# Output sums over the pointwise result's plane, with a new order of the work between two images

## What was changed

`finish` writes the sum over `res` instead of over `feat`, and the stores read `res`. A chunk of `res` is therefore written anew (`result`, and the next image's first write into the same memory, `high`) only when the store of that chunk has landed; `y_out` is now counted by part, not by tile. The next image's high halves wait for the sum (`y_ok`) and not for the store, and so do the low halves. In the lists, `hi_a` of tiles 0 to 2 stands earlier, that of tile 3 stands inside the last output tile instead of behind it, `low_a` of tiles 1 to 3 stands earlier on VectorE (tile 3 ahead of the last `finish`), TensorE's statistics of tiles 2 and 3 are shifted by one or two chunks, and the transposes and their evictions on ScalarE by one chunk later.

```diff
--- before.py
+++ after.py
@@ -389,7 +389,7 @@
         rmax_ok = sem("rmax_ok", T)
         mask2_ok = sem("mask2_ok", T)
         y_ok = sem("y_ok", PARTS * T)
-        y_out = [sem(f"y_out{u}", PARTS, 16) for u in range(T)]
+        y_out = [sem(f"y_out{h}", T, 16) for h in range(PARTS)]
 
 
         FIRST_V, FIRST_A = 2, 1
@@ -463,7 +463,7 @@
                     for h in range(PARTS):
                         px = slice(h * N // PARTS, (h + 1) * N // PARTS)
                         sp.wait_ge(y_ok, nth(y_ok, b, PARTS * u + h + 1))
-                        sp.dma_start(ov[b, u, :, px], feat[:, u, px]).then_inc(y_out[u], 16)
+                        sp.dma_start(ov[b, u, :, px], res[:, px]).then_inc(y_out[h], 16)
                     if not last and u < 2:
                         load_x(b + 1, u + 2)
 
@@ -487,8 +487,8 @@
             for b in range(B):
                 body(b, b == B - 1)
 
-            for u in range(T):
-                sp.wait_ge(y_out[u], nth(y_out[u], B, 0))
+            for h in range(PARTS):
+                sp.wait_ge(y_out[h], nth(y_out[h], B, 0))
 
 
         @block.gpsimd
@@ -496,6 +496,8 @@
 
             def lo_a(batch, t):
                 pool.wait_ge(a_hi, nth(a_hi, batch, 2 * t + 2))
+                if batch > 0 and t < T - 1:
+                    pool.wait_ge(y_ok, nth(y_ok, batch - 1, PARTS * t + 6))
                 px = slice(0, LOP0[t] if batch == 0 else LOP)
                 pool.tensor_tensor(halves[t][:, 1, px], staged(batch, t)[:, px],
                                    halves[t][:, 0, px], ALU.subtract).then_inc(a_lop, 1)
@@ -614,7 +616,7 @@
                     act.wait_ge(a_lov, 1)
                     act.wait_ge(a_lop, 1)
                 if b_free is not None and t < T - 1:
-                    act.wait_ge(y_out[t], nth(y_out[t], b_free, PARTS))
+                    act.wait_ge(y_ok, nth(y_ok, b_free, PARTS * t + 2 * (h + 1)))
                 if t == T - 1 and batch > 0:
 
                     act.wait_ge(a_lov, nth(a_lov, batch, t))
@@ -672,8 +674,8 @@
             def result(b, u, j):
                 n = u * NC + j
                 act.wait_ge(pw_ok, nth(pw_ok, b, n + 1))
-                if u > 0 and j % (NC // PARTS) == 0:
-                    act.wait_ge(y_ok, nth(y_ok, b, PARTS * (u - 1) + 1 + j // (NC // PARTS)))
+                if u > 0:
+                    act.wait_ge(y_out[j], nth(y_out[j], b, u))
                 act.activation(res[:, j * MM:(j + 1) * MM], pw_ps[n], ACT.Relu,
                                bias=c2[:, u:u + 1], scale=i2[:, u:u + 1]).then_inc(r_ok, 1)
 
@@ -714,6 +716,9 @@
                 def high(s, g):
                     n = s * NG + g
                     act.wait_ge(att_ok, nth(att_ok, b, n + 1))
+                    if n == 0 and b > 0:
+                        for h in range(PARTS):
+                            act.wait_ge(y_out[h], nth(y_out[h], b, 0))
                     if g == 0 and s > 0:
                         act.wait_ge(up_ok, nth(up_ok, b, s))
                     act.activation(attn_highs(g), paired(attn[g % 2]), ACT.Identity).then_inc(ahi_ok, 1)
@@ -764,7 +769,7 @@
                 for u in range(T):
                     for j in range(NC):
                         if not last and u == T - 1:
-                            for e in (2 * j - 4, 2 * j - 3):
+                            for e in (2 * j - 6, 2 * j - 5):
                                 if e >= 0 and EV_OWNER[e] == 'a':
                                     take_block(b + 1, e)
                         result(b, u, j)
@@ -773,15 +778,14 @@
                         if j == NC - 1:
                             over(b, u, j)
 
-                        for k, at in enumerate(((1, 4), (1, 5), (2, 4), (2, 5), (3, 4), (3, 5))):
+                        for k, at in enumerate(((1, 2), (1, 3), (2, 1), (2, 2), (3, 1), (3, 2),
+                                                 (3, 5), (3, 6))):
                             if not last and (u, j) == at:
                                 hi_a(b + 1, k // 2, k % 2, b)
                 if not last:
-                    for e in range(EARLY - 4, EARLY):
+                    for e in range(EARLY - 6, EARLY):
                         if EV_OWNER[e] == 'a':
                             take_block(b + 1, e)
-                    for h in range(2):
-                        hi_a(b + 1, T - 1, h, b)
 
 
             act.dma_start(prm_rows, params.rearrange("(r p) -> r p", p=P)).then_inc(prm_in, 16)
@@ -854,6 +858,8 @@
 
             def low_a(batch, t):
                 dve.wait_ge(a_hi, nth(a_hi, batch, 2 * t + 2))
+                if batch > 0 and t < T - 1:
+                    dve.wait_ge(y_ok, nth(y_ok, batch - 1, PARTS * (t + 1)))
                 px = slice(LOP0[t] if batch == 0 else LOP, N)
                 dve.tensor_tensor(halves[t][:, 1, px], staged(batch, t)[:, px],
                                   halves[t][:, 0, px], ALU.subtract).then_inc(a_lov, 1)
@@ -1062,7 +1068,7 @@
                 dve.wait_ge(mask2_ok, nth(mask2_ok, b, u + 1))
                 for h in range(PARTS):
                     px = slice(h * N // PARTS, (h + 1) * N // PARTS)
-                    dve.scalar_tensor_tensor(feat[:, u, px], res[:, px], mask2, feat[:, u, px],
+                    dve.scalar_tensor_tensor(res[:, px], res[:, px], mask2, feat[:, u, px],
                                              ALU.mult, ALU.add).then_inc(y_ok, 1)
 
             def body(b, last):
@@ -1126,12 +1132,13 @@
                     low_a(nb, 0)
                     finish(b, 1)
                     stats_a(nb, 2)
+                    low_a(nb, 1)
                     spread_a(nb, 2)
-                    low_a(nb, 1)
                     scale_a(nb, 2)
                     finish(b, 2)
                     take_block(nb, 0)
                     take_block(nb, 1)
+                    low_a(nb, 2)
                     take_block(nb, 3)
                     stats_a(nb, 3)
                     take_block(nb, 5)
@@ -1139,12 +1146,11 @@
                     scale_a(nb, 3)
                     take_block(nb, 8)
                     take_block(nb, 9)
-                    low_a(nb, 2)
+                    low_a(nb, 3)
                     take_block(nb, 12)
                     take_block(nb, 13)
                     take_block(nb, 15)
                     finish(b, 3)
-                    low_a(nb, 3)
                     for e in (16, 18, 20):
                         take_block(nb, e)
 
@@ -1551,17 +1557,17 @@
                         pointwise(b, u, j, [T - 1] if u * NC + j < AHEAD else range(T))
                         if last:
                             continue
-                        for t, at in enumerate(((0, 3), (1, 0), (2, 6), (3, 4))):
+                        for t, at in enumerate(((0, 3), (1, 0), (2, 4), (3, 5))):
                             if (u, j) == at:
                                 stat_a(b + 1, t)
-                        for t, at in enumerate(((0, 4), (1, 2), (2, 7), (3, 4))):
+                        for t, at in enumerate(((0, 4), (1, 2), (2, 6), (3, 5))):
                             if (u, j) == at:
                                 spread_a(b + 1, t)
                         if u == T - 1:
-                            if j == 1:
+                            if j == 2:
                                 pe.wait_ge(a_lov, nth(a_lov, b + 1, 2))
                                 pe.wait_ge(a_lop, nth(a_lop, b + 1, 2))
-                            for e in range(max(2 * j - 2, 0), 2 * j if j < NC - 1 else EARLY):
+                            for e in range(max(2 * j - 4, 0), 2 * j - 2 if j < NC - 1 else EARLY):
                                 turn_block(b + 1, e)
 
                 if not last:
```

## The program it belongs to

```
x = x + L0(groupnorm(x))      # 3 rounds: attention = softmax(f^T b), b = f * attention, normalised;
                              # then the reconstruction b * attention^T
x = x + L1(groupnorm(x))      # L1: depthwise 3x3, BN, ReLU, prune planes with max < 4.0;
                              # h = 1x1 convolution 512 -> 512; r = relu(BN(h));
                              # a plane (image, channel) of r with max < 0.001 becomes 0
return x                      # the last sum, per plane:  y = x1 + mask2 * r
```

## Baseline

| | before |
|---|---|
| median of 3 runs | 693.54 us |
| profiled execution, its own time | 694.44 us |
| its span on the slowest core (core 7) | 692.7 us |
| spans of the 8 cores | 687.6 to 692.7 us |
| mean granted TensorE clock of the 8 cores | 0.944 to 0.955 |
| TensorE busy (matmul) | 591.6 us, 85% |
| VectorE busy | 454.6 us, 66% |
| ScalarE busy | 364.9 us, 53% |
| GpSimd busy | 190.9 us, 28% |
| store of one part (256 KB), issue to landing, min/median/max of 64 | 2.1/3.0/11.7 us |

### Profiler output for the unedited kernel

The page is one execution under the profiler, slowest core; times in us unless marked ns, Lnnn a source line. Parts: engine busy times, 40 slices in busy tenths (PEclk is TensorE's granted clock), DMA queues, the critical chain, the costliest instruction groups (busy, mean ns, idle before and its releaser), DMA issues.

```text
span 692.7 us, 16720 instructions; the slowest of 8 cores (687.6 to 692.7 us)
## 1 busy us (share of the span) xinstructions
PE 591.6 (85%) x7273; PEld 336.5 (49%) x7273; DVE 454.6 (66%) x692; ACT 364.9 (53%) x521; POOL 190.9 (28%) x134
## 2 busy tenths in 40 slices
PE   0344979989889999899967979899979999999993
PEld 0313864847444445344434774748444444444441
DVE  4789683626459999874668775445459999812333
ACT  0467452212319897757445943122325988775552
POOL 1442113232104674401220411332203665410000
PEclk9975999999989999999998999999989999999997
DMA  8800010002355632702616130000365542003333
GB/s 245 308 2 1 3 64 1 3 1 69 118 160 145 158 101 63 242 29 94 193 50 243 62 123 2 3 1 5 120 171 143 161 126 66 21 4 118 122 122 121
DMA packets 28410, 65.56 MB, mean 95 GB/s; under 512 B 5898, under 2 KB 14130, under 8 KB 26930
## 3 DMA queue, kind: packets, MB, share of 16 engines
q1 hardware_dynamic: 27760, 64.35, 30.5%
q10 hardware_dynamic: 578, 0.15, 0.1%
HBM read 35.82 MB, written 17.83 MB: 77 GB/s over the span
## 4 chain that ended last, share of the span: by engine, by line
PE 42%; DVE 41%; DMA 6%; issue 5%; ACT 5%; POOL 1%; SPq 0%; DVEq 0%; ACTq 0%
PE banks L1471 15%; DVE banks L1037 12%; PE banks L1298 9%; PE banks L1331 7%; DVE feat L969 5%; DVE feat L1065 4%; DVE pad L998 4%; PE banks L1338 3%; DVE bn_s L821 3%; PE banks L1314 2%; DVE small L844 2%; DMA pad<-x 2%; DMA y<-feat 2%; DMA att<-pad 1%; PE banks L1444 1%
## 5 line engine op out<-in xcount | busy, mean ns | idle before, releaser
L1471 PE MATMUL banks<-pix,w 128*128 128x512 f16 x768 | 172.5, 385 | 1.2 <-ACT work L659 0.7
L1444 PE MATMUL banks<-pad,diag 64*64 64x512 f16 x648 | 149.5, 385 | 7.5 <-DMA att<-pad 7.5
L1446 PE MATMUL banks<-att,diag 64*64 64x512 f16 x648 | 149.5, 385 | 0.0
L1448 PE MATMUL banks<-att,diag 64*64 64x512 f16 x648 | 149.5, 385 | 0.0
L1450 PE MATMUL banks<-pad,diag 64*64 64x512 f16 x648 | 149.5, 385 | 0.0
L1471 PEld LDWEIGHTS banks<-pix,w 128*128 128x128 f16 x768 | 75.5, 100 | 93.1 <-issue 6.3
L1444 PEld LDWEIGHTS banks<-pad,diag 64*64 64x64 f16 x648 | 68.0, 108 | 67.3 <-issue 17.0
L1037 DVE SCALAR_TENSOR_TENSOR banks<-feat,small,banks 128x1024 f32<-128x1024 f32 (+1 forms) x72 | 91.2, 1270 | 1.5
L558 POOL TENSOR_TENSOR pix<-work,pix 128x1024 f16<-128x1024 f32 x32 | 68.3, 2134 | 83.2 <-ACT pix L667 83.2
L677 ACT ACTIVATE att<-banks,c,i 128x512 f32<-128x512 f32 x64 | 49.2, 775 | 62.0 <-PE banks L1471 49.8
L1450 PEld LDWEIGHTS banks<-pad,diag 64*64 64x64 f16 x648 | 68.0, 108 | 5.9
(11 more groups left out here) (217 smaller groups left out, 1057.7 us busy)
## 6 DMA issues: line engine op xcount, KB each, us to landing
stage<-x SPq DMA_DIRECT2D x32, 512.0 KB, 5.2
y<-feat SPq DMA_DIRECT2D x64, 256.0 KB, 3.0
att<-pad SPq DMA_DIRECT2D x128, 82.5 KB, 2.5
pad<-x SPq DMA_DIRECT2D x3, 2048.0 KB, 12.4
stage<-x SPq DMA_DIRECT2D x2, 2048.0 KB, 10.6
stage<-x SPq DMA_DIRECT2D x2, 1024.0 KB, 8.6
att<-x SPq DMA_DIRECT2D x1, 2048.0 KB, 21.1
feat<-x SPq DMA_DIRECT2D x1, 2048.0 KB, 22.9
```

What stands on the lines that cost most here:

```text
L1444: mm(out[1][0:H], diag[0:H, t % 2, ws, i, 0, :], img16[0:H, xs, r + HR:r + ROWS, dx:dx + WW], start=first, stop=end)
L1446: mm(out[1][H:P], diag[0:H, t % 2, ws, i, 1, :], swap[0:H, k_sw, xs, dy:dy + HR, dx:dx + WW], start=first, stop=end)
L1448: mm(out[0][0:H], diag[H:P, t % 2, ws, i, 1, :], swap[H:P, k_sw, xs, dy:dy + HR, dx:dx + WW], start=first, stop=end)
L1471: ins = mm(pw_ps[n], w16[:, t, ws, u * P:(u + 1) * P], hid[:, j, t, hs, :], start=(t == 0 and ws + hs == 0), stop=(t == T - 1 and ws == 1))
```

## On the chip

Run time went up by 1.5%.

| | before | changed |
|---|---|---|
| median | 693.37 us (692.57 to 695.05, 4 runs) | 704.2 us (701.55 to 705.84, 4 runs) |
| ratio to before, 95% interval | | 1.0149 [1.0118, 1.018] |
| profiled execution's own time; span of the slowest core | 694.44; 692.7 us | 703.8; 702.0 us |
| spans of the 8 cores | 687.6 to 692.7 us | 691.4 to 702.0 us |
| TensorE busy (matmul), VectorE, ScalarE, GpSimd | 591.6, 454.6, 364.9, 190.9 us | 595.9, 456.4, 365.0, 183.2 us |

What follows compares the result with a forecast made beforehand. At the image boundary TensorE waits 13.9 us for the next image's preparation; taking stores out of that chain was to bring the last logits some 8.5 us earlier, at no cost in the second image's tail: 693.5 - 8.5 = 685.0 us, range 680.5 to 691.0.

Steps and rivals of the forecast that it cites:

- TensorE waits for the next image's preparation at the boundary, 13.9 us: Image boundary, before: 2.7 us for tile 2's statistics, 4.2 for tile 1's low half, most of 7.0 for evictions.
- The splits and loads come earlier: Boundary: tile 0's split about 4 us earlier, tile 1's split near 349, tile 3's load near 350, some 11 us earlier.
- TensorE's own work leaves it at the end of the transposes about 5 us earlier: Boundary, from 349 us on: TensorE's own work limits the gain; last logits begin near 398 instead of 406.6, some 8.5 earlier.
- About 5 us stay in waits for statistics: Boundary: about 5 of the 13.9 us remain as TensorE waits for the statistics of tiles 2 and 3.
- A result's wait for its store fits in the four banks: Result chunks: sums 2.6, mask and first sum 1.1, store 3.0, new result 0.8, some 7.6 us; four banks give 10.4.
- The other side: Stores behind 2 MB loads land up to 11.7 us after issue; three output tiles lose about 4 each; slower: chance 0.09.

## Afterwards

### Why the prediction was wrong

The main cause first. The change is slower because of the order it gives ScalarE's and VectorE's lists in the last output tile of the first image. With that tile's lists put back, and everything else of the change kept, the kernel took 690.6 us, 2.6 us under the kernel before that ran beside it; the change as it is took 704.2 us, 10.8 over its own. The forecast was 685.0 us, in a range of 680.5 to 691.0.

- **TensorE waits for the next image's preparation at the boundary, 13.9 us.** This held. Those waits nearly went: the one for the low half from 4.2 us to none, those for VectorE's evictions from 7.0 to 0.5 us.
- **The splits and loads come earlier: tile 0's split by 4 us, tile 3's load by 11.** Right in direction, the second too large. Tile 0's split came 5.0 us earlier. Counted from the first pointwise matmul, the loads of tiles 2 and 3 went out 5.0 and 7.9 us earlier.
- **TensorE's own work leaves it at the end of the transposes about 5 us earlier, and the last logits come 8.5 us earlier.** This is the step that failed. TensorE ended the pointwise matmuls of the last tile, between which the transposes stand, 6.2 us later (114.1 against 107.9 us after the start), and the last tile's logits came 8.5 us later (132.6 against 124.1). I had let the early load carry through as if each engine could take up its piece when its input was there. An engine takes its list in order. ScalarE's evictions of the transposes, which TensorE needs after three blocks, stood behind the held results, behind tile 2's high half, and behind tile 3's high half, which itself waited 7.0 us for a scaling. TensorE waited 13.4 us for those evictions, against 1.4 before (slowest core). Of the 7.0 us, 2.9 are a collision that the new order makes: a one-column operation of VectorE in front of the scaling took 3.04 us beside a GpSimd subtraction, and 0.16 before. What that collision costs the kernel was not tried alone.
- **About 5 us stay in waits for statistics.** For tiles 2 and 3 they were 2.6 us in the slowest core. But I placed all remaining waits there and none on ScalarE. Putting only tile 3's high and low halves back gave 696.8 us, 4.4 over the kernel before, so these are 6.4 us of the loss. Moving tile 2's low half behind the statistics as well gave 695.9 (2.7 over), no difference that can be shown, though the statistics began 10.6 us earlier. The other 5.3 us (695.9 to 690.6) belong to tile 2's high half, tile 2's low half two evictions further on, the place of tile 3's statistics on TensorE, and the transposes' shift by one chunk; these were not tried apart.
- **A result's wait for its store fits in the four banks: 7.6 of 10.4 us** (its terms add up to 7.5). Right for the second image: 274.0 us from its first update to the end in both kernels (median core). In the first image it held for output tiles 1 and 2, whose TensorE time did not grow. In the last tile the store queued behind the 2 MB load and landed up to 7.6 us after its issue, not the 3.0 of the sum, and ScalarE stood idle 10.3 us for the first result; TensorE itself lost only 1.2 us to that, the rest through the evictions behind it. With the load moved behind the stores the result came 4.8 us earlier and the load 9.1 us later, and the kernel took 702.3 us, 9.9 over the kernel before in place of 10.8, which the intervals do not tell from nothing. With the last tile's lists in their old order the result was held as long, and the kernel was under the time before: held results cost where evictions stand behind them.
- **The other side: stores queue behind the loads, about 697 us.** It named a real wait, but not the main cause. The new sums and stores alone, all lists in their old order, took 697.9 us, 5.5 over the kernel before: there the early loads are missing, and output tile 2 runs out of banks for 6.8 us. The order alone took 710.6 us, 18.2 over it, because its early high halves wait for stores that the old sums need. The two parts of the change need each other: together, with the last tile in its old order, they gain 0.43% [0.23%, 0.63%].

So the gain that was forecast exists in part, 2.6 us of 8.5 on the slowest core and 4.9 on the median core, and the last tile's order costs 13.4. About 3.5 us of the 10.8 are a wider spread between the cores (slowest over median core 5.9 us, and 2.4 before), whose cause stays open. TensorE's clock adds to the price: in 370 to 380 us of the slowest core, where it waited 5.5 us, it was granted 0.67 of full speed, and a chunk of 12 matmuls took 4.84 us there in place of 2.75.

### What to carry to other kernels

When a piece of work moves earlier in an engine's list, cost what it moves in front of, not only what it enables: list for each engine, in the new order, when each piece's input arrives, and look for a later piece that another engine is waiting for. Evictions that free the matrix engine's banks are such pieces; work for the next image that waits for a long chain (load, statistics, scaling) belongs behind them, even if it could start a little sooner between them. If a change has a new data flow and a new order, time each alone: here they lose 5.5 and 18.2 us alone, and gain 2.6 together once one tile's order is left out.

### What the runs showed of the hardware

Operations of VectorE with two inputs and GpSimd's subtractions block each other for whole instructions. Four rows of core 7 of the changed kernel:

```profile
323.02 2.83 DVE L864 TENSOR_TENSOR feat<-stage,feat 128x2560 f16<-128x2560 f32 x1 [2.44 <-ACT feat L625]
323.06 5.74 POOL L502 TENSOR_TENSOR feat<-stage,feat 128x1536 f16<-128x1536 f32 x1 [5.13 <-ACT feat L625]
...
351.28 3.10 POOL L502 TENSOR_TENSOR feat<-pad,feat 128x1536 f16<-128x1536 f32 x1
...
351.35 3.05 DVE L848 SCALAR_TENSOR_TENSOR small<-small 128x1 f32<-128x1 f32 x1 [0.66 <-POOL small L508]
```

GpSimd's subtraction takes 3.10 us when it starts first and 5.74 when VectorE's, of 2.83 us, starts just ahead of it. VectorE's one-column operation takes 0.16 us elsewhere (at 317.97 us) and 3.05 us when it starts 0.07 us behind GpSimd's, ending with it; before the change it took 3.04 us at the same place. This 2.9 us lies on the way to tile 2's scaling and to the sums of output tile 2 in both kernels (the load of tile 3 does not wait for it: it goes out at 354.45 us, when GpSimd's subtraction of 351.28 has ended). In the changed kernel the same happens once more, at 383.78 us in front of tile 3's scaling. The Trainium skill, page "SBUF — State Buffer", section "SBUF: two separate sides", says that VectorE and GpSimd share a port pair by an exclusive lock held for the whole instruction; these rows agree.

The boundary draws the lower of the two clock levels when TensorE waits. Summed over the stretch from the first pointwise matmul to the second image's first update, the records hold TensorE at 1.2 GHz for 11.9 us before, 15.4 in the changed kernel, 20.5 with the order alone and 8.5 with the last tile in its old order (medians of the 8 cores); TensorE is idle there for 18.6, 23.6, 28.5 and 15.5 us. Idle time in all does not settle it: with the sums and stores alone it is 21.2 us, and the lower clock lasts 20.5. The Trainium skill, page "TensorE: Matmul & The Clock Gate", section "What's actually happening", has the full clock depend on how busy the engine has been; the traces agree in that of those four kernels the ones with more idle time have more of the lower clock.

The clock also makes most of the difference between cores in the second image. From its first update to the end the 64 profiled cores of the eight kernels took 269.8 to 277.8 us; less half of each core's time at 1.2 GHz (an estimate of what the lower clock costs, as it doubles a busy TensorE's time) it is 262.2 to 265.3 us. In the changed kernel core 6 took 270.0 us with 13.7 us at 1.2 GHz, and core 7 took 276.8 with 24.9.
